# Attention operand stacks gathered by DMA in an eight-layer kernel, with queries and keys made from x

## The chip, the cores and the metric

One Trainium2 chip with 8 cores. Each core runs the same program on its own sequence of 512 tokens by 128 channels, with no traffic between the cores. The metric is the device time in microseconds of the slowest of the 8 cores.

## The reference, cut to what matters

Four blocks of an attention and a feed-forward layer each, all of them with a modulated layer norm in front and a gate behind. The change touches the third and the fourth attention (called attention 2 and attention 3 here, as the kernel's names a2 and a3 do), and the norms ahead of them.

```python
h = layernorm(x) * (1 + ca) + sa                      # in front of every layer; x: [512, 128] on one core
# attention 2: 16 heads of width 8, causal
q, k, v = split(h @ w_qkv + b_qkv)
a2 = softmax(causal(q k^T / sqrt(8))) v ;  x = x + ga * (a2 @ w_out + b_out)
# feed-forward 2: top-2 of 8 low-rank experts over one dense layer (f2); x = x + gb * f2(h)
# attention 3: 8 heads of width 16, not causal, with a layer norm of its own
xn = (h - mean(h)) * rsqrt(var(h) + 1e-5) * gamma + beta
q, k = xn @ Wq + bq, xn @ Wk + bk ;  v = xn @ Wv + bv
a3 = softmax(q k^T / 4) v, summed over groups ;  x = x + ga * a3
# feed-forward 3: picks 64 of 512 tokens, a small attention and a gelu layer on these (f3)
```

## The kernel before, in words

Everything lies with channels on the 128 partitions and the 512 tokens along the free axis. Five engines run programs of their own (`first_pe` and `second_pe` for TensorE, and so on), written out by hand in a fixed order, with semaphores between them. SyncE (SP) issues all loads first, in the order of the dictionary `loads`: positions, constants of the norm, x, columns and a bias row, then the weights. Behind them it waits for f0's end to load `choose` (3 MB), for the second norm's input of half 2 to load the mask, and last it stores the output.

A layer norm (`ln_pe`, `ln_act`, `ln_dve`, lines 376 to 420) works on two halves of 256 tokens: a matmul with a centring matrix (line 386), Square on ScalarE (400), a matmul with 1/128 that makes the mean square (390), Ln and Exp on ScalarE (403, 406), the product with the reciprocal deviation (413) and scale and shift (418) on VectorE. The queries and keys come from its result `h` by a matmul each (1124 and 1125, 1656 and 1657), VectorE adds the bias and scales (1140, 1142, 1692, 1694), and each is cut into three bf16 parts, in turn by ScalarE (1189, 1192) and VectorE (1181, 1184), so that six products of parts give nearly f32 precision. Then the stacks begin.

A stack (`stack`, line 1229) is one tile of 128 partitions in which the parts of one pair of heads (width 8) or one head (width 16) stand below each other, so that one matmul yields all products. It is made by three matmuls of 128x512 with selection matrices `choose`, into bank 6, and written out by ScalarE (1322, 1325). Each attention has 8 stacks of q and 8 of k: 48 matmuls and 16 evictions. The first of them are made ahead of the loop (2 stacks in attention 2, 4 in attention 3), the others inside it, by `next_stack`, when `stack_due` names one for step n.

The loop (`att_pe`, `att_act`, `att_dve`) runs over 32 steps in attention 2 and 16 in attention 3, and some more that drain it. A step n is a tile of 128 queries for a pair p = n // 4. In order, TensorE does in a step: the stack that is due; the transposed scores T of step n - 7 (line 1268), whose exponentials ScalarE makes (1348) and Pool masks in attention 2 (1377); the values' product PV of step n - 9 (1287, f32, four matmuls); for n % 4 = 1 the transposes M of the pair's largest scores (1297), which ScalarE and VectorE (1355, 1411) write as two rows of the stack of q; and the scores S of step n (1311), half by half, each behind the largest score that VectorE found in that bank (1420 or 1423). When a pair's four steps are done, VectorE cuts its largest scores into parts (1432, 1438).

**Fillers.** TensorE is kept busy where it would wait: `warm()` (line 358) issues `WARM[spot]` matmuls of zeros (128x256, line 366), and `spot` counts the calls of `warm()` in the order in which TensorE's program is written out, with no regard to the place of the call. No call is counted while `place["bank"]` is None, that is from step 7 of each attention to its end, and in the inner part of f2. The list has 134 numbers, and before the change there are 134 counted calls:

```python
def warm():
    if place["bank"] is None:
        return
    spot = place["warm"]; place["warm"] += 1
    for _ in range(WARM[spot] if spot < len(WARM) else 0):
        nc.tensor.matmul(ps[place["bank"]][:, 0:256], zerosb[:], zerosb_wide[:], start=True, stop=True)
```

The places of the counted calls from the norm ahead of attention 2 on, counted from 0, as the program before makes them (a number that isn't told is a call of the same part with 0 or few fillers):

```
46-49   norm before attention 2          50 qkv2_pe    51 a2_pe    52 att_pe, before the first stacks
53,59,62  next_stack at steps 0, 3, 4    54-61, 63-70  scores and M of steps 0 to 6 of attention 2
71      before the output product of attention 2 (waits for VectorE's normalised output, line 1444)
72,73   norm (2,1): before the centring matmul of half 0, of half 1     74,75 before its mean squares
76      f2_pe, waits for h      77 before f2's slot rows (line 1518)     78 before f2's spreads (1523)
79-82   norm (2,2)    83,84  norm (2,3): before centring half 0, half 1      85,86 before its mean squares
87      a3_pe, waits for the norm       88 att_pe, before the first stacks of attention 3
89,91,94,97,100,104,108  next_stack at steps 0 to 6     90 and the rest up to 110: scores and M of steps 0 to 6
111     after attention 3, waits for its normalised output     112 between its two rounds of transposes
113,114 norm (2,4): before centring half 0, half 1      115,116 before its mean squares, half 0, half 1
117     f3_pe, waits for h      118 before f3's transposes of the chosen tokens (line 1740)
119,120 between these and f3's q, k, v      121 before lines 1766, 1767     122 before line 1771
123-127 before f3's scores (1776), its transposes (1786) and its values (1795; 126 and 127 half way)
128     before line 1800     129 before 1803     130 before 1806     131 before 1810     132 before 1815     133 before 1819
```

## Time and profile before

| what | us |
|---|---|
| median of 3 runs | 366.29 (365.35 to 371.67) |
| the profiled execution, its own time | 368.69 |
| its span, from first to last instruction, slowest core (core 3) | 367.0 |
| spans of the 8 cores in it | 360.4 to 367.0 |
| busy: PE, DVE, ACT, POOL | 339.2, 214.1, 150.6, 31.0 |
| 547 fillers (line 366) within PE's busy time | 74.1 |

Times of single rows count from the span's start. PE is TensorE, PEld its weight loads, DVE VectorE, ACT ScalarE, SPq SyncE's queue. A row of the timeline reads: start, length, engine, line, operation, output<-inputs with shapes, count, and in brackets the idle time before it with what ended it. Rows of the timeline that stand for several instructions give the time from the first to the last. The profiled execution's own time is 1.7 us over its span.

### The profile page before, as it was taken

The page shows a single profiled execution, that of the slowest core. Times are in us where ns is not written, and L with a number is a line of the kernel's source. Part 1 is how long each engine was busy: PE and PEld are TensorE (multiplying, and loading weights), DVE is VectorE, ACT ScalarE, POOL GpSimd, SP SyncE. Part 2 cuts the span into 40 slices and gives each one's busy share as a digit, 9 for nine tenths or more (in the row PEclk, how much of TensorE's full clock was granted, in tenths as well). Part 3 has the DMA queues.
Part 4 walks back from the last instruction along what each step waited for, and adds up shares of the span by engine and source line. Part 5 has one row for each costly group of instructions (what it writes and reads, how often), then busy time and mean ns, then how long its engine had stood idle before and what let it go on. Part 6 is the DMA issues. An engine that isn't in the chain of part 4 may idle for free.

```text
span 367.0 us, 6108 instructions; the slowest of 8 cores (360.4 to 367.0 us)
## 1 busy us (share of the span) xinstructions
PE 339.2 (92%) x2474; PEld 193.5 (53%) x2474; DVE 214.1 (58%) x559; ACT 150.6 (41%) x259; POOL 31.0 (8%) x62
## 2 busy tenths in 40 slices
PE   6999979999898999999798989999999999998996
PEld 3677668558663564233223643446644222677773
DVE  5644624377565657767863367753557573237763
ACT  2223231446443443566746425222535758330132
POOL 5000000000000016122123000000030000000000
PEclk9999987899998999999989999999999999999999
DMA  7999929100000000000000210000000000000000
GB/s 146 323 300 275 288 78 294 51 2 4 4 1 0 2 0 0 2 0 3 1 0 3 65 51 1 0 0 0 2 0 2 0 0 2 0 3 1 2 0 29
DMA packets 8046, 17.72 MB, mean 48 GB/s; under 512 B 3183, under 2 KB 5713, under 8 KB 7378
## 3 DMA queue, kind: packets, MB, share of 16 engines
q1 hardware_dynamic: 8018, 17.33, 15.8%
q8 instruction: 19, 0.31, 0.4%
q14 instruction: 9, 0.07, 0.1%
HBM read 17.07 MB, written 0.26 MB: 47 GB/s over the span
## 4 chain that ended last, share of the span: by engine, by line
PE 68%; DVE 19%; ACT 6%; issue 3%; DMA 1%; SPq 0%; DVEq 0%
PE banks L1287 8%; PE banks L366 6%; PE banks L1229 6%; PE banks L1311 4%; PE banks L1268 3%; PE banks L386 3%; DVE banks L1420 3%; PE banks L390 2%; PE banks L1504 2%; PE banks L1505 2%; ACT rstd L403 2%; PE banks L562 2%; DVE sq L413 1%; DVE tiles L1411 1%; DMA X<-in_x 1%
## 5 line engine op out<-in xcount | busy, mean ns | idle before, releaser
L366 PE MATMUL banks<-zerosb_wide,zerosb 128*128 128x256 bf16 x547 | 74.1, 283 | 1.3 <-POOL zerosb_wide L2207 1.3
L366 PEld LDWEIGHTS banks<-zerosb_wide,zerosb 128*128 128x128 bf16 x547 | 54.1, 102 | 18.7 <-issue 6.6
L1348 ACT ACTIVATE wide<-banks 128x1024 f32<-128x1024 f32 (+3 forms) x48 | 38.2, 809 | 8.7 <-PE banks L1268 8.4
L1287 PE MATMUL banks<-wide 128*64 128x512 f32 (+3 forms) x192 | 41.1, 518 | 0.5 <-ACT rstd L1332 0.5
L1420 DVE CUSTOM_DVE_ANT_0 banks<-banks,const 128x128 f32<-128x128 f32 (+3 forms) x64 | 30.7, 510 | 10.8 <-PE banks L1311 10.2
L1311 PE MATMUL banks<-tiles 128*128 128x512 bf16 (+4 forms) x96 | 24.6, 336 | 3.7 <-DVE small L1420 3.0
L1229 PE MATMUL banks<-tiles,f 128*128 128x512 bf16 x96 | 25.8, 385 | 2.0 <-DVE tiles L1184 0.9
L1423 DVE TENSOR_REDUCE small<-banks 128x1 f32<-128x512 f32 x32 | 20.5, 684 | 6.4 <-PE banks L1311 6.3
L1311 PEld LDWEIGHTS banks<-tiles 64*128 64x128 bf16 (+1 forms) x96 | 7.4, 94 | 25.8 <-DVE small L1420 12.2
L1268 PE MATMUL banks<-tiles 128*128 128x512 bf16 (+4 forms) x96 | 20.1, 330 | 0.2 <-ACT tiles L1355 0.2
L400 ACT ACTIVATE sq<-banks 128x256 f32<-128x256 f32 x18 | 6.9, 384 | 32.3 <-PE banks L386 32.0
L413 DVE TENSOR_TENSOR sq<-banks,rstd 128x256 f32<-128x256 f32 x18 | 6.8, 420 | 20.2 <-ACT rstd L406 20.2
L1287 PEld LDWEIGHTS banks<-wide 128*64 128x64 f32 x192 | 10.2, 136 | 14.3 <-issue 10.3
L1325 ACT ACTIVATE tiles<-banks,const 128x512 bf16<-128x512 f32 x13 | 8.9, 687 | 20.0 <-PE banks L1229 20.0
L1377 POOL TENSOR_SCALAR_AFFINE_SELECT wide<-wide 128x256 f32<-128x256 f32 x32 | 13.0, 407 | 45.2 <-ACT wide L1348 44.9
L1322 ACT ACTIVATE tiles<-banks 128x512 bf16<-128x512 f32 x16 | 9.6, 597 | 13.0 <-PE banks L1229 13.0
L1229 PEld LDWEIGHTS banks<-tiles,f 128*128 128x128 bf16 x96 | 7.3, 98 | 13.9 <-issue 3.7
L1396 DVE COPY sq<-banks 32x512 f32<-32x512 f32 x8 | 5.5, 685 | 15.1 <-PE banks L1287 15.1
L1268 PEld LDWEIGHTS banks<-tiles 64*128 64x128 bf16 (+1 forms) x96 | 5.9, 95 | 13.7 <-issue 7.0
L1411 DVE CAST tiles<-banks 2x512 bf16<-2x512 f32 x12 | 8.4, 697 | 6.0 <-PE banks L1297 5.9
L390 PE MATMUL banks<-sq,const 128*128 128x256 f32 x36 | 11.7, 456 | 0.1
L386 PE MATMUL banks<-X,const 128*128 128x256 f32 x28 | 9.5, 472 | 2.4 <-DMA X<-in_x 2.3
(455 smaller groups left out, 553.4 us busy)
## 6 DMA issues: line engine op xcount, KB each, us to landing
f<-in_stack_const SPq DMA_DIRECT2D x1, 3072.0 KB, 14.2
f<-in_L_ffn_f SPq DMA_DIRECT2D x1, 2048.0 KB, 16.1
f<-in_f_down SPq DMA_DIRECT2D x1, 2048.0 KB, 21.4
turned<-in_f_turned SPq DMA_DIRECT2D x1, 1728.0 KB, 12.2
wide<-in_wmod SPq DMA_DIRECT2D x1, 1152.0 KB, 9.5
wide<-in_mask SPq DMA_DIRECT2D x1, 1024.0 KB, 5.4
wide<-in_L_attn_Wv SPq DMA_DIRECT2D x1, 512.0 KB
w<-in_L_ffn_w SPq DMA_DIRECT2D x2, 256.0 KB, 11.6
```

The source lines that it names most:

```text
L366: nc.tensor.matmul(ps[place["bank"]][:, 0:256], zerosb[:], zerosb_wide[:], start=True, stop=True)
L386: nc.tensor.matmul(b[v], k("center"), src[:, half_of(v)], start=True, stop=True).then_inc(sem(f"ln_mean{th}"), 1)
L390: nc.tensor.matmul(b[2 + v], mean_m, s[:, half_of(v)], start=True, stop=True).then_inc(sem(f"ln_var{th}"), 1)
L1229: i = nc.tensor.matmul(ps[bank], choose[:, a, j, which, tile_of(width, unit), :], parts[a][which][j], start=(j == 0), stop=(j == 2))
L1268: i = nc.tensor.matmul(banks[:, t_banks(t).start + half, o:T], k_stack[s][r, 128 * j:128 * j + 128], q_stack[s][r, o:T], start=True, stop= ...
L1287: i = nc.tensor.matmul(ps[PV_BANK][64 * half:64 * half + 64, o:T], values[:, c:c + 64], exps[:, ring(v).start + half, o:T], start=v % (ste ...
L1311: nc.tensor.matmul(ps[S_BANK[half]][:, 0:L], q_stack[s][r, 128 * i:128 * i + 128], k_stack[s][r, 0:L], start=True, stop=True, tile_positio ...
L1348: nc.scalar.activation(exps[:, ring(t), o:T], banks[:, t_banks(t), o:T], ACT.Exp).then_inc(sem("att_exp"), 1)
L1377: nc.gpsimd.affine_select(exps[:, ring(t), o:o + 128], exps[:, ring(t), o:o + 128], [[0, 2], [1, 128]], ALU.is_ge, 0.0, base=0, channel_mu ...
L1411: nc.vector.tensor_copy(q_stack[s][96:98, :], ps[X_BANK][96:98, :]).then_inc(sem("att_mrowD"), 1)
L1420: nc.vector.tensor_tensor_reduce(ps[S_BANK[half]][:, 0:L], ps[S_BANK[half]][:, 0:L], k("causal")[:, T - L:T], 1.0, -3.0e38, ALU.add, ALU.m ...
L1423: nc.vector.tensor_reduce(top, ps[S_BANK[half]], AX.X, ALU.max).then_inc(sem("att_max"), 1)
```

## The change

1. Attention 2 builds only the stacks of pairs 0 and 1 by matmul, attention 3 only its first 4 units (`BUILT`); the other 12 stacks of attention 2 and 8 of attention 3 are gathered by DMA. SP writes the parts, each repeated for its slots, to a tensor `image` in DRAM (12 DMAs in attention 2 and 6 in attention 3, three quarters of 2 MB each time), waits until they have landed, and reads the stacks from there (12 and 8 DMAs of 128 KB, one 1 KB row for each partition). The two slots that hold zeros or minus ones are written ahead of time, after f0. TensorE, ScalarE and VectorE wait for a pair's semaphore (`pairs_loaded`) at its first use, pair 2 at step 8.
2. Queries and keys are made from x (attention 3: from h) by weights that are scaled, centred (`qk_fold_pe`: two matmuls of one column and one of 256, in the stage ahead) and evicted early; the products are multiplied by the reciprocal deviation afterwards, and the bias goes into the first part. v still comes from the normalised h.
3. x and the columns come first on SP's queue; the constants of the norm, the positions and the bias row are issued by ScalarE ahead of its first table load.
4. Pool scales the weights (twelve small operations) ahead of its wait for attention 2.
5. The list `WARM` has four numbers changed, at positions 35, 52, 83 and 88, and is 134 numbers long as before; `qkv2_pe` calls `warm()` once, as before, now behind a bias matmul.

The diff, cut to its core:

```diff
-WARM = [12, 0, 0, 0, 8, 7, 8, 16, 0, 2, 0, 9, 0, 0, 8, 0, 0, 0, 7, 0, 0, 0, 6, 0, 0, 0, 0, 6, 0, 0, 0, 6, 0, 0, 0, 19, 0, 6, 4, 9, 0, 0, 0,
-        0, 0, 6, 6, 0, 2, 0, 19, 0, 19, 8, 0, 3, 0, 3, 1, 0, 0, 0, 3, 0, 0, 0, 4, 0, 0, 7, 1, 21, 6, 0, 0, 0, 19, 0, 6, 6, 0, 2, 0, 17, 0,
-        2, 0, 18, 21, 7, 0, 3, 0, 0, 3, 0, 0, 3, 0, 0, 3, 0, 0, 0, 0, 7, 0, 0, 4, 0, 2, 21, 7, 6, 0, 2, 0, 19, 55, 0, 0, 10, 0, 3, 10, 11,
-        0, 0, 5, 4, 14, 5, 5, 5]
+WARM = [12, 0, 0, 0, 8, 7, 8, 16, 0, 2, 0, 9, 0, 0, 8, 0, 0, 0, 7, 0, 0, 0, 6, 0, 0, 0, 0, 6, 0, 0, 0, 6, 0, 0, 0, 13, 0, 6, 4, 9, 0, 0,
+        0, 0, 0, 6, 6, 0, 2, 0, 19, 0, 8, 8, 0, 3, 0, 3, 1, 0, 0, 0, 3, 0, 0, 0, 4, 0, 0, 7, 1, 21, 6, 0, 0, 0, 19, 0, 6, 6, 0, 2, 0, 11,
+        0, 2, 0, 18, 9, 7, 0, 3, 0, 0, 3, 0, 0, 3, 0, 0, 3, 0, 0, 0, 0, 7, 0, 0, 4, 0, 2, 21, 7, 6, 0, 2, 0, 19, 55, 0, 0, 10, 0, 3, 10,
+        11, 0, 0, 5, 4, 14, 5, 5, 5]
...
+BUILT = {HD4: 2, D16: 4}
...
         def stack_due(width, n):
             unit = units_of(width) * (n // 4 + 1) + (n % 4 // 2 if width == 16 else 0)
-            if unit >= 8 or (width == 8 and n % 4 in (1, 2)):
+            if unit >= BUILT[width] or (width == 8 and n % 4 in (1, 2)):
                 return None
             return (n % 2, unit)
...
+        def pairs_sync(sync, width, a):
+            name = ("a2", "a3")[a]
+            order = [(0, 0, "_hi", 1), (1, 0, "_hi", 2), (0, 1, "_mid", 1), (1, 1, "_mid", 2), (0, 2, "_parts", 1), (1, 2, "_parts", 2)]
+            for which, part, made, count in order:
+                sync.wait_ge(sem(name + made), at(name + made, count))
...
+                        sync.dma_start(to[half][:, slots], src[64 * half:64 * half + 64].rearrange("p (o n) -> p o n", o=1).broadcast_to([64, n, 256]))\
+                            .then_inc(sem("image"), 16)
...
+            sync.wait_ge(sem("image"), 16 * (12 if width == 8 else 12 + 6))
+            for p in range(2, 8 if width == 8 else 4):
+                for tile in ((p,) if width == 8 else (p, p + 4)):
+                    for which in range(2):
+                        from_image = image[width][which].rearrange("(s p d) n -> p s d n", s=128 // width, p=8)[tile]
+                        sync.dma_start(u[4 * which + tile // 2].bitcast(I32)[:, 256 * (tile % 2):256 * (tile % 2) + 256], from_image)\
+                            .then_inc(sem("pairs%d" % p), 16)
...
+        def qk_ln_dve(dve, a, th, n, q_bank, k_bank):
...
+            for v in range(2):
+                dve.wait_ge(sem(f"ln_std{th}"), at(f"ln_std{th}", 2 * n - 1 + v))
+                i = nc.vector.tensor_tensor(q_full[:, half_of(v)], ps[q_bank][:, half_of(v)], r[:, half_of(v)], ALU.mult)
...
+            nc.vector.tensor_tensor(k_full, ps[k_bank], r[:], ALU.mult).then_inc(sem(name + "_qk"), 1)
+            for v in range(2):
+                nc.vector.tensor_tensor(s[:, half_of(v)], b[v], r[:, half_of(v)], ALU.mult).then_inc(sem(f"ln_norm{th}"), 1)
...
             ln_pe(pe, 1, 5, x_pass, "x_passed", 1)
+            qk_raw_pe(pe, 0, x_pass[:], 1, 3)
             qkv2_pe(pe)
...
             ln_pe(pe, 2, 2, X2, "ln_x2", 2)
+            qk_fold_pe(pe, 1)
             ln_pe(pe, 2, 3, h2, "ln_h2", 2)
+            qk_raw_pe(pe, 1, h2[:], 0, 1)
             a3_pe(pe)
...
+        loads_act = {
+            "ln_consts_in": [const_part("center", "freq")],
+            "pos_in": [(pos_i, d["positions"])],
+            "bias_in": [(bias_row[:, 0:384], d["bias_row"])],
+        }
```

## Rows read from the trace of the kernel before

**Rows 1.** Spans and clocks of the cores.

```profile
core 1: 360.4 us, clock 0.995
...
core 3: 367.0 us, clock 0.977
```

**Rows 2.** The page, chain that ended last, by engine.

```profile
PE 68%; DVE 19%; ACT 6%; issue 3%; DMA 1%; SPq 0%; DVEq 0%
```

**Rows 3.** Timeline, DVE of core 1, largest scores going out in attention 2.

```profile
152.65 0.19 DVE L1432 CAST max_part<-small 128x8 bf16<-128x8 f32 x1
...
159.90 0.19 DVE L1432 CAST max_part<-small 128x8 bf16<-128x8 f32 x1
...
182.75 0.19 DVE L1432 CAST max_part<-small 128x8 bf16<-128x8 f32 x1
...
188.76 0.18 DVE L1432 CAST max_part<-small 128x8 bf16<-128x8 f32 x1
```

**Rows 4.** Timeline, PE of core 3, attention 3.

```profile
291.29 0.81 PE L1229 MATMUL banks<-tiles,f 128*128 128x512 bf16 x3
...
293.91 0.59 PE L1268 MATMUL banks<-tiles 128*128 128x512 bf16 x2
...
295.89 0.59 PE L1268 MATMUL banks<-tiles 128*128 128x512 bf16 x2
```

**Rows 5.** Timeline, DVE of core 3, attention 3.

```profile
279.74 0.70 DVE L1411 CAST tiles<-banks 2x512 bf16<-2x512 f32 x1 [1.04 <-PE banks L1297]
```

**Rows 6.** Timeline, core 3, from the norm to the first stacks, attention 2.

```profile
129.67 0.76 DVE L413 TENSOR_TENSOR sq<-banks,rstd 128x256 f32<-128x256 f32 x2 [2.11 <-ACT rstd L406]
...
132.43 0.75 DVE L1140 TENSOR_SCALAR sq<-banks,columns 128x512 f32<-128x512 f32 x1 [1.35 <-PE banks L1124]
...
136.05 0.69 DVE L1184 TENSOR_TENSOR tiles<-rstd,tiles 128x512 bf16<-128x512 f32 x1
...
136.80 1.47 PE L1229 MATMUL banks<-tiles,f 128*128 128x512 bf16 x6 [0.44 <-DVE tiles L1184]
```

**Rows 7.** Timeline, core 3, the start.

```profile
0.81 0.38 SPq L2177 DMA_DIRECT2D tiles<-in_positions  x1
...
1.71 0.42 SPq L2177 DMA_DIRECT2D X<-in_x  x1
...
6.32 2.08 PE L386 MATMUL banks<-X,const 128*128 128x256 f32 x4 [2.26 <-DMA X<-in_x]
```

**Rows 8.** DMA issues: KB, us from issue to landing.

```profile
wide<-in_mask SPq DMA_DIRECT2D x1, 1024.0 KB, 5.4
...
w1s<-in_L_ffn_w SPq DMA_DIRECT2D x1, 256.0 KB, 10.8
```

**Rows 9.** Timeline, core 3, last stage (fillers are line 366).

```profile
330.00 6.17 PE L366 MATMUL banks<-zerosb_wide,zerosb 128*128 128x256 bf16 x55
...
337.56 0.66 PE L1740 MATMUL banks<-const,tiles 128*128 128x128 f32 x4 [1.40 <-DVE tiles L1881]
...
345.26 1.00 PE L1771 MATMUL banks<-tiles 128*128 128x64 f32 x8
...
346.48 1.98 PE L1776 MATMUL banks<-wide 128*128 128x512 f32 x4
```

**Rows 10.** Timeline, PE of core 3, three places where fillers arrive.

```profile
207.30 1.13 PE L386 MATMUL banks<-X,const 128*128 128x256 f32 x4
...
219.10 0.41 PE L1518 MATMUL banks<-identb,small 128*64 128x128 bf16 x4 [0.76 <-DVE small L1613]
...
325.09 1.12 PE L390 MATMUL banks<-sq,const 128*128 128x256 f32 x4
```

**Rows 11.** Windows, core 3: busy PE, PEld, DVE, ACT, POOL; then clock, DMA.

```profile
48.00:49.00 1.00, 0.00 (x0) 0.00 (x0) 0.00 (x0) 0.74 (x1) 0.00 (x0) 1.00 0.43 124
...
50.00:51.00 1.00, 1.00 (x24) 1.00 (x22) 0.00 (x0) 0.00 (x0) 0.00 (x0) 0.50 0.09 16
...
53.00:54.00 1.00, 1.00 (x29) 0.91 (x24) 0.19 (x1) 0.85 (x1) 0.00 (x0) 1.00 0.00 0
```

More of the change, by code:

```diff
@@ L94, in constant_table, with slots_of, term_rows @@
     return np.concatenate([np.asarray(v, dtype=np.float32) for v in parts.values()], axis=1), at
-PRODUCTS = ((0, 0, 1, 1, 0, 2), (0, 1, 0, 1, 2, 0))
-STACK_ROWS = {HD4: 64, D16: 128}
-def row_of(width):
-    c = np.arange(STACK_ROWS[width])
-    if width == D16:
-        return np.where(c < 96, c // D16, 6), c % D16
-    return np.where(c < 32, c // HD4, np.where((c >= 34) & (c < 50), 4 + (c - 34) // HD4, 6)), np.where(c < 32, c, c - 34) % HD4
+PRODUCTS = ((0, 0, 0, 1, 1, 2), (0, 1, 2, 0, 1, 0))
+SLOTS = {HD4: (0, 1, 2, 3, 5, 6), D16: (2, 0, 4, 1, 5, 3)}
+MAX_SLOT = {HD4: 4, D16: 6}
+BUILT = {HD4: 2, D16: 4}
+def slots_of(width, which, part):
+    at = sorted(s for s, q in zip(SLOTS[width], PRODUCTS[which]) if q == part)
+    return slice(at[0], at[-1] + 1, at[1] - at[0] if len(at) > 1 else 1)
+def term_rows(width):
+    c = np.arange(8 * width)
+    term = np.full(8, 6)
+    for n, s in enumerate(SLOTS[width]):
+        term[s] = n
+    return term[c // width], c % width
 def bf16_bits(values):
@@ new lines, in qk_inputs, with qk_fold_pe @@
+        def qk_inputs():
+            return ((wqkv2, mod(2, 1), mod(2, 0), 1.0 / np.sqrt(8.0), (vec("bq2"), vec("bk2"))),
+                    (wqk3, vec("L3_attn_gamma"), vec("L3_attn_beta"), 0.25, (vec("L3_attn_bq"), vec("L3_attn_bk"))))
+        def qk_fold_pe(pe, a):
+            weights = (wqkv2, wqk3)[a]
+            pe.wait_ge(sem("qk_scaled"), 4)
+            for which in range(2):
+                i = nc.tensor.matmul(ps[(2, 7)[a]][:, which:which + 1], weights[:, 128 * which:128 * which + 128], qk_shift[a][:, which:which + 1], start=True, stop=True)
+            i.then_inc(sem("qk_b%d" % (a + 2)), 1)
+            nc.tensor.matmul(ps[1][:, 0:256], k("center"), qk_scaled[a], start=True, stop=True).then_inc(sem("qk_w%d" % (a + 2)), 1)
@@ new lines, in qk_parts_act @@
+        def qk_parts_act(act, a, th, n, dst, scale, shift):
+            name = ("a2", "a3")[a]
+            s = (sq, sq2)[th - 1]
+            act.wait_ge(sem("qk_biased"), a + 1)
+            for which in range(2):
+                act.wait_ge(sem(name + "_qk"), at(name + "_qk", which + 1))
+                nc.scalar.activation(parts[a][which][0], (q_full, k_full)[which], ACT.Identity, bias=qk_bias[a][:, which:which + 1]).then_inc(sem(name + "_hi"), 1)
+            for v in range(2):
+                act.wait_ge(sem(f"ln_norm{th}"), at(f"ln_norm{th}", 2 * n - 1 + v))
+                nc.scalar.activation(dst[:, half_of(v)], s[:, half_of(v)], ACT.Identity, scale=scale, bias=shift).then_inc(sem(f"ln_h{th}"), 1)
+            for which in range(2):
+                act.wait_ge(sem(name + "_rest"), at(name + "_rest", which + 1))
+                nc.scalar.activation(parts[a][which][1], (q_full, k_full)[which], ACT.Copy).then_inc(sem(name + "_mid"), 1)
@@ L1203, in stack_due @@
             unit = units_of(width) * (n // 4 + 1) + (n % 4 // 2 if width == 16 else 0)
-            if unit >= 8 or (width == 8 and n % 4 in (1, 2)):
+            if unit >= BUILT[width] or (width == 8 and n % 4 in (1, 2)):
                 return None
             return (n % 2, unit)
-        def built(width, n):
-            return sum(1 for e in range(n + 1) if stack_due(width, e) is not None) + 2 * units_of(width)
         def t_banks(t):
@@ L1223, in att_pe @@
             causal = width == 8
-            steps, sb_, pb = steps_of(width), 32 * a, 8 * a
+            steps, sb_, pb, st0 = steps_of(width), 32 * a, 8 * a, 4 * a
             def stack(which, unit, bank):
                 for j in range(3):
-                    i = nc.tensor.matmul(ps[bank], choose[:, a, j, which, tile_of(width, unit), :], parts[a][which][j], start=(j == 0), stop=(j == 2))
+                    i = nc.tensor.matmul(ps[bank], choose[:, j, which, 2 * a + unit, :], parts[a][which][j], start=(j == 0), stop=(j == 2))
                 i.then_inc(sem("att_st"), 1)
@@ L2020, in first_act @@
             ln_act(act, 1, 4)
+            qk_fold_act(act, 0)
             f1_act(act)
@@ L2195, in _ @@
         def _(act):
+            for group, copies in loads_act.items():
+                for dst, src in copies:
+                    act.dma_start(dst, src).then_inc(sem(group), 16)
             log_exp_tables()
```

181 lines of the change are left out of this document (115 added, 66 removed), and 2 rows, old and new, of the table SHARED.

## The prediction

> **What bounds the kernel now.** I read the cores first: core 3 spans 367.0 us at a mean clock of 0.977, core 1 360.4 at 0.995 [rows 1]. The same program therefore loses 6.6 us where 0.018 of the clock is missing; 0.018 of 367 us are 6.6 us of full clock, so what TensorE loses to its lower level comes out on the path, one for one. The chain that ended last agrees: 68% of the span is TensorE, 19% VectorE [rows 2]. TensorE's program is in order, and so everything put into it ahead of a critical matmul counts, fillers too. The sum below is made against the profiled execution (368.69, of which 367.0 is span); the runs' median is 366.29, 2.4 lower.
>
> **Part 1, the stacks out of the loops.** Attention 2 drops 36 matmuls. How long a pair takes without them stands in the trace: core 1 cuts a pair's largest scores at 152.65 and 159.90, 7.25 us apart, with two stacks between, and at 182.75 and 188.76, 6.01 apart, where none is left to build [rows 3]. That is 1.24 a pair; five pairs (2 to 6) give 6.2. Pair 1 has VectorE as its limit already and gives 0.3: 6.5. From both sides: 5.0, if VectorE keeps more of it, and 12 x 0.64 = 7.7 (the price of a stack in [rows 4]), if each stack's slot returned whole; I stay at the row, since the stack-free pair is the very case. What is late next is VectorE's scores.
> Attention 3 drops 24 matmuls. Step 11, with a stack, takes 291.29 to 293.91 = 2.62; step 12, without, 293.91 to 295.89 = 1.98 [rows 4]; steps 9 to 11 give 3 x 0.64 = 1.9. Earlier, VectorE waits 1.04 us for the M transposes behind a stack and 7 fillers [rows 5]: 1.0. The other stacks of steps 4 to 8 would be 4 x 0.64 = 2.6, of which I give half to VectorE's own pace: 1.3. Together 4.2; bounds 3 and 8 x 0.64 = 5.1.
> ScalarE's 20 evictions were beside TensorE and give nothing by themselves.
>
> **Part 2, queries and keys from x.** Between the first product of the norm at 129.67 and the first stack at 136.80 lie 7.13 us [rows 6], and in attention 3 it is the same to 0.01. Afterwards q and k are already in PSUM when the deviation is ready, and VectorE's queue sets the pace: two half products 0.76, k 0.69, two norm halves 0.76, two sums with bias at 0.75, two differences at 0.69 [rows 6], together 5.1, with gaps 5.4. Gain 1.75 in each attention, bounds 1.0 and 2.0. The folding (two one-column products and one of 256 columns, 0.9 us) stands where TensorE waits for a norm, paid for by 6 fewer fillers; without that cover it would cost 0.9. v comes later by 1.5 us, but its spreading by Pool is needed only at step 9.
>
> **Part 3, the start.** x is issued at 1.71 behind two others and could go at 0.81; TensorE waits for it until 6.32 [rows 7]. Gain 0.9 if the issue decides, 0.45 if the bytes do (the constants, which were issued 0.45 ahead of x, still compete with it); I take 0.7. The Trainium skill (DMA: Bandwidth & Descriptors, section Issuing engines are not separate DMA queues) says that issuing from several engines saves only the time to issue; by that rule it would be at most the 0.9 of the rows.
>
> **Part 4, the images.** The first stack starts at 136.80 on core 3 [rows 6]; pair 2's largest scores are cut near 158 there (152.65 on core 1 [rows 3], which runs 5.5 us ahead), one pair of 6 to 7 us after step 8, so step 8 is near 151, and with the gains about 13 us behind the last part. Attention 3 has more room. SP then issues its last writes (0.4 each), waits, and issues reads. The mask's 1 MB lands 5.4 us after its issue, while 256 KB in 256-byte pieces took 10.8 [rows 8]. With 1 KB rows I take the former rate: writes landed 4 us after the last part, pair 2 some 4 us later. That is hidden, at 0; at the slow row's rate 1.5 MB would take tens of us and stop both loops, if the cover is gone. The mask waits for the second norm of half 2 anyway. The same page of the Trainium skill (section Anatomy of one DMA) puts a fixed cost of about 2 us on each DMA, most of it the wait for the write's completion; two trips would be 4 us by it, still within the 13.
>
> Gains: 6.5 + 4.2 + 3.5 + 0.7 = 14.9.
>
> **Part 5, the fillers, which I hold for decisive.** `warm()` numbers its calls. Attention 2 no longer calls `next_stack` at step 4 (call 62), attention 3 no longer at steps 4, 5 and 6 (calls 100, 104, 108); no call is added. The list keeps its 134 numbers, and its four edits stand at the old positions. So from call 62 on every number goes to the place behind the one meant for it: one place late up to attention 3's step 4, then two, three and, from its step 6 on, four. The number of place p goes to p + 1, later p + 4. A filler costs 6.17 / 55 = 0.112 us [rows 9] unless TensorE waited there anyway. Place by place:
> - Ahead of the norm (2,1), 21 instead of 6, then 6 instead of 0 between its halves; the first centring matmul starts at 207.30 right behind x [rows 10]: 1.4 + 0.6 = 2.0.
> - Ahead of f2's slot rows, 19 instead of 0, where TensorE sat idle 0.76 [rows 10]: 2.1 - 0.8 = 1.3.
> - Between the halves of the norms (2,2) and (2,3), 6 and 11: 0.6 + 1.1 = 1.7.
> - Attention 3: 18 before its first stacks where 9 were meant, 0.8; 7 between its first late stack and its first scores, and 2 more before, 0.9: 1.7.
> - Norm (2,4): 21 and 7 ahead of its mean squares (325.09 [rows 10]) instead of 2 and 0: 2.8.
> - f3: the 55 stood where TensorE waited from 330.0 to 337.56 for VectorE [rows 9] and cost nothing. Now they stand in front of line 1771 (345.26), whose successor at 346.48 is on the path [rows 9]: 6.1. Also 19 for 10 ahead of line 1766, 0.8, and 3, 10 and 11 ahead of the values and lines 1800 and 1803, 1.6: together 8.5.
> Sum at full clock 18.0; bounds 14, if more of it falls into waits, and 20.
>
> **The clock.** Where the numbers went from, TensorE now waits without work, for at least the time of the missing fillers: 2.2 us after attention 2 (21 to 1), 2.1 before f2 (19 to 0), 2.0 before attention 3's v (18 to 0), 2.4 after attention 3 (21 to 0), and from 330.0 to 337.56 in f3 (55 to 0). On core 3 the windows show TensorE idle for the whole microsecond of 48 to 49 at a granted clock of 1.00, then 0.50, that is 1.2 instead of 2.4 GHz, at 50 to 51, and 1.00 again by 53 [rows 11]. What the lower level costs: four passes of a centring matmul take 2.08 us at the start [rows 7] and 1.13 in the warm norm [rows 10], 1.84 times as much. For the 7.5 us gap I count on it: the 3 us of work from line 1740 on take 2.4 more. For the other four I take 1 us each: half of the some 4 us between the rows at 1.00 would be 2, and some gaps leave the clock alone. Together 6.4; bounds 2 and 15 (no gap but f3's answered; every gap answered at 2 to 3 us, as the slowest of 8 cores counts).
>
> **Sum.** 368.69 - 14.9 + 18.0 + 6.4 = 378.2; on the median's footing 366.29 + 9.5 = 375.8, and I say **376.0**.
>
> **The rivals.**
> - A, the other side: the fillers are a matter of idle time after all, because the stages behind attention 2 wait for VectorE and ScalarE, and the clock holds. Then the 14.9 remain: 351 to 354, faster. For it: most of the 547 fillers before cost nothing. Against it: the 55 cannot be absorbed, since line 1771 was ready with 0 us to spare and its successor is on the path; that alone is 6.1. It decides only if the displaced numbers cost less than 7.6 in all. Chance 0.1, and that only for the part with more than 2%.
> - B, half of it: fillers at 14 to 16, the clock answers only in f3, and the stacks return their 7.7 and 5.1. Then 366.29 - 17 + 14 + 2.4 to 366.29 - 15 + 16 + 2.4: 366 to 370, no difference that can be told. Chance 0.25.
> - C, images late: the reads land after step 8, and TensorE, ScalarE and VectorE stand. For it: 18 DMAs wait on one another, all 8 cores at once; against it: 13 us of room and 1 MB in 5.4 us. With 5 us of stall in each attention 376 + 10 = 386. Chance 0.07.
> - D, the clock stays low through most of f2 and f3, where the matmuls between the gaps are short: another 8 us, 384. Chance 0.1.
> My own forecast has 0.48.
> A measurement of this kernel can tell about 2% (7.3 us) from no change. Above 373.6: forecast nearly whole, C and D, 0.62. Within: B and the low end of the forecast, 0.27. Below 359: 0.11. The range takes B's 366 and D's 384 with a little room: 366 to 385.
>
> **What would show it.** Right: 3, 10 and 55 fillers at other lines than before, the 55 between lines 1767 and 1771; TensorE idle for 7 us ahead of line 1740 and its matmuls there twice as long, with a granted clock under 1.00; pairs of attention 2 at 6.0 us; first stack 5.4 us after the norm's deviation; line 386's first matmul near 5.6 us on core 3; no wait for a DMA at step 8 of either attention; 483 fillers in all. Attention 2's end some 9 us earlier than before, all of it lost again by f3's end. Wrong: if the 55 cost under 3 us, if the loops gain under 8 us together, or if a wait for `pairs` shows up, the sum was right only by chance.

## The result, and the profile after

The changed kernel takes 387.29 us (median of 4 runs, 383.42 to 408.41) against 366.17 beside it; the ratio is 1.050, 95% interval 1.041 to 1.059. Two of the four runs (388.59 and 408.41) were slow ones, in which some cores show a still lower clock, and the ratio leaves these out. On the footing of 366.2 the ratio is 384.5 us, 18.3 above before, where I had 9.7. The median lies 2 us over my range's upper end of 385, the ratio's value just inside it.

Every core has grown, and every core's clock has dropped (before: 360.4 to 367.0 us at 0.976 to 0.995; two of them in [rows 1]):

```profile
core 2: 377.1 us, clock 0.944
...
core 4: 373.5 us, clock 0.962
...
core 6: 381.7 us, clock 0.922
```

The shares of the chain that ended last have hardly moved [rows 2], but 12% of it are now fillers, where before it was 6%. The page's chain, by engine and by line (L386 is the filler):

```profile
PE 69%; DVE 19%; ACT 6%; issue 4%; DMA 1%; DVEq 0%; ACTq 0%
PE banks L386 12%; PE banks L1392 8%; PE banks L1419 4%; DVE banks L1530 3%; PE banks L406 3%; PE banks L1373 2%; PE banks L410 2%; PE banks L1337 2%; DVE small L1533 2%; PE banks L1614 2%; PE banks L1615 2%; PE banks L582 1%; DVE tiles L1521 1%; PE banks L1852 1%; DVE sq L433 1%
```

The chain in order of time (core 6; start, length, engine, output, line, count) shows which fillers: the displaced 21 behind attention 2, the 19 in f2, the 18 of attention 3, the 21 ahead of norm (2,4), and in f3 the 19 and the 55.

```profile
197.93 3.10 PE banks L386 x21
...
215.83 2.07 PE banks L386 x19
...
264.23 3.63 PE banks L386 x18
...
325.39 2.52 PE banks L386 x21
...
349.58 2.08 PE banks L386 x19
351.88 6.00 PE banks L386 x55
```

The timeline of PE on core 2, last stage, is the counterpart of [rows 9]. Line 1843 is line 1740 of before, 1874 is 1771, 1879 is 1776.

```profile
336.05 1.11 PE L1843 MATMUL banks<-const,tiles 128*128 128x128 f32 x4 [7.41 <-DVE tiles L1984]
336.95 2.04 PE L1846 MATMUL banks<-wide,tiles 128*128 128x137 f32 x8
...
344.87 2.24 PE L386 MATMUL banks<-zerosb_wide,zerosb 128*128 128x256 bf16 x19
346.94 0.27 PE L1869 MATMUL banks<-const,tiles 128*128 128x128 f32 x1
347.05 0.27 PE L1870 MATMUL banks<-const,tiles 128*128 128x128 f32 x1
347.17 6.16 PE L386 MATMUL banks<-zerosb_wide,zerosb 128*128 128x256 bf16 x55
353.17 1.00 PE L1874 MATMUL banks<-tiles 128*128 128x64 f32 x8
354.01 1.94 PE L1879 MATMUL banks<-wide 128*128 128x512 f32 x4
```

Three things are to be seen: a wait of 7.41 us in which TensorE runs nothing, the first product behind it at 1.11 us instead of 0.66, and 55 fillers between two steps that used to stand 1.2 us apart. The windows of the same core (busy PE, PEld, DVE, ACT, POOL; then clock, DMA share, GB/s) say what the wait does to the clock, as in [rows 11]:

```profile
335.00:336.00 1.00, 0.00 (x0) 0.00 (x0) 0.95 (x3) 0.00 (x0) 0.00 (x0) 0.50 0.00 0
...
340.00:341.00 1.00, 1.00 (x7) 1.00 (x6) 0.29 (x1) 0.39 (x2) 0.00 (x0) 0.50 0.00 0
```

The change's own parts do work. On the same core, DVE: the norm's product starts at 122.57, and the stacks start at 127.77, 5.20 us later (7.13 before, [rows 6]). At the start the first centring product runs at 4.97 and now waits for the constants, no longer for x [rows 7].

```profile
122.57 0.76 DVE L1022 TENSOR_TENSOR tiles<-banks,rstd 128x256 f32<-128x256 f32 x2 [2.15 <-PE banks L1012]
```

```profile
4.97 1.10 PE L406 MATMUL banks<-X,const 128*128 128x256 f32 x4 [0.91 <-DMA const<-in_const]
...
127.77 1.47 PE L1337 MATMUL banks<-tiles,f 128*128 128x512 bf16 x6
```

### The profile page after: what moved, and what is told of

The parts are those of the page before. It is cut to its first block, busy times and chain, and to the rows that moved or that the text cites. A ratio compares the mean times of both kernels' runs of the same rounds, so it can differ in the third digit from the quotient of the medians.

```text
span 381.7 us, 5931 instructions; the slowest of 8 cores (373.5 to 381.7 us)
## 1 busy us (share of the span) xinstructions
PE 329.1 (86%) x2356; PEld 189.3 (50%) x2362; DVE 210.9 (55%) x559; ACT 142.7 (37%) x245; POOL 33.6 (9%) x74
## 4 chain that ended last, share of the span: by engine, by line
PE 69%; DVE 19%; ACT 6%; issue 4%; DMA 1%; DVEq 0%; ACTq 0%
PE banks L386 12%; PE banks L1392 8%; PE banks L1419 4%; DVE banks L1530 3%; PE banks L406 3%; PE banks L1373 2%; PE banks L410 2%; PE banks L1337 2%; DVE small L1533 2%; PE banks L1614 2%; PE banks L1615 2%; PE banks L582 1%; DVE tiles L1521 1%; PE banks L1852 1%; DVE sq L433 1%
## 5 line engine op out<-in xcount | busy, mean ns | idle before, releaser
L386 PE MATMUL banks<-zerosb_wide,zerosb 128*128 128x256 bf16 x483 | 68.1, 289 | 1.3 <-POOL zerosb_wide L2333 1.3
L386 PEld LDWEIGHTS banks<-zerosb_wide,zerosb 128*128 128x128 bf16 x483 | 48.9, 104 | 19.4 <-issue 7.4
L1392 PE MATMUL banks<-wide 128*64 128x512 f32 (+3 forms) x192 | 43.6, 545 | 0.5 <-ACT rstd L1440 0.5
L1419 PE MATMUL banks<-tiles 128*128 128x512 bf16 (+4 forms) x95 | 27.2, 354 | 8.9 <-DVE small L1530 6.8
L1373 PE MATMUL banks<-tiles 128*128 128x512 bf16 (+4 forms) x95 | 22.3, 351 | 0.4 <-ACT tiles L1464 0.2
L433 DVE TENSOR_TENSOR sq<-banks,rstd 128x256 f32<-128x256 f32 x14 | 5.3, 419 | 20.8 <-ACT rstd L426 20.6
L1464 ACT ACTIVATE tiles<-banks 2x512 bf16<-2x512 f32 x12 | 7.1, 588 | 10.5 <-PE banks L1403 10.3
L1475 POOL TENSOR_TENSOR wide<-state,const 128x1024 f32<-128x1024 f32 x2 | 4.7, 2358 | 70.4 <-ACT state L1236 70.4
L423 ACT ACTIVATE rstd<-banks,const 128x256 f32<-128x256 f32 x18 | 8.4, 474 | 6.5 <-PE banks L410 6.3
L1699 ACT ACTIVATE wide<-banks 128x512 f32<-128x512 f32 x8 | 4.8, 597 | 12.2 <-PE banks L1615 12.2
```

The lines of the kernel that those rows point to most:

```text
L433: nc.vector.tensor_tensor(s[:, half_of(v)], b[v], r[:, half_of(v)], ALU.mult).then_inc(sem(f"ln_norm{th}"), 1)
L1373: i = nc.tensor.matmul(banks[:, t_banks(t).start + half, o:T], k_stack[s][r, 128 * j:128 * j + 128], q_stack[s][r, o:T], start=True, stop= ...
L1392: i = nc.tensor.matmul(ps[PV_BANK][64 * half:64 * half + 64, o:T], values[:, c:c + 64], exps[:, ring(v).start + half, o:T], start=v % (ste ...
L1419: nc.tensor.matmul(ps[S_BANK[half]][:, 0:L], q_stack[s][r, 128 * i:128 * i + 128], k_stack[s][r, 0:L], start=True, stop=True, tile_positio ...
```

## The experiments

My theory was: the change itself gains some 15 us, the displaced list of fillers loses more, partly as work, partly by the clock. The rivals: the clock falls because the new structure leaves TensorE idle in attention 2, or the gathering and folding are slow themselves. "Place" is the number of a call as the kernel before counts them; edits of the list are written place by place. One per cent of the kernel before is 3.66 us. All ratios are against the kernel before; gains and losses below are differences of ratios times 3.66. The 95% intervals of two runs together leave some 2.5 to 4 us either way on such a difference, so smaller differences are read from the stretches of the timeline, each from one profiled execution.

**1. The list aligned.**

```diff
 # places 62, 100, 104, 108: their calls no longer exist
-..., 3, 1, 0, 0, 0, 3, 0, 0, 0, 4, ...   (places 57 to 66; 134 numbers in all)
+..., 3, 1, 0, 0, 0, 0, 0, 0, 4, ...      (the 3 of place 62 is out, like those of 100, 104, 108; 130 in all)
```

> The changed kernel with the fillers' list cut by the four numbers whose calls no longer exist (places 62, 100, 104 and 108), so that every number is back at the place it was meant for; nothing else differs. Theory 1, the displaced fillers are what makes the change slower: 387 less the whole loss, since the parts of the change itself gain: first norm, heads and loops 10 to 15 us by the forecast, some of it kept back by VectorE, so 353 to 360 us, the granted clock of all cores back above 0.97, and the stretch from the norm (2,1) to the end no longer than before. Theory 2, the clock falls because the change leaves TensorE less work in attention 2 (36 stack matmuls and 12 fillers gone), whatever the list's order: 370 to 385 us, with the granted clock still low in the loops. Theory 3, the moved DMAs and the folding are themselves slow: attention 2 and 3 no shorter than before, 366 to 372.

Measured: 354.83 us, ratio 0.970 (0.964 to 0.976), 11.0 us better than before. The same change with each number at its place is faster than both kernels. Theory 1 holds, the rivals fall: six of the eight cores are back at 0.976 to 0.995, the other two at 0.966 and 0.956.

**2. The displacement alone, in the kernel before.**

```diff
 # kernel before, place by place, the numbers that the changed kernel issues
-71: 21   72: 6    76: 19   77: 0    87: 18   111: 21   115: 2    118: 55   122: 0
+71: 1    72: 21   76: 0    77: 19   87: 0    111: 0    115: 21   118: 0    122: 55
...
```

> The kernel before, stacks by matmul and all, with nothing changed but its list of fillers: the numbers as the changed kernel issues them, place by place (displaced by one from call 62 on, by two, three and four from attention 3 on), with 0 at the four places that the changed kernel lacks. Theory 1: the displacement alone costs what I forecast for the fillers and the clock, 18 + 6, or more, since the measured kernel was 11 us worse than the forecast: 385 to 400 us. Theory 2 (the loss belongs to the new structure, which lets TensorE idle in attention 2): 366 to 374.

The kernel that ran keeps the old numbers 3, 3, 0 and 4 at those four places, not 0: 10 fillers more, at most 1.1 us. It also takes over the changed list's 13 and 8 at places 35 and 52, 17 fillers fewer than before. Measured: 394.84, ratio 1.079 (1.073 to 1.086): 29.0 us lost, in a kernel that has neither images nor folding. From the aligned to the changed kernel it is 1.050 - 0.970 = 29.3. The two agree within their intervals, so the loss belongs to the list.

**3. Only f3's numbers restored.**

```diff
 # changed kernel
-117: 6    118: 0    121: 19   122: 55   123: 0   124: 0    125: 10
+117: 19   118: 55   121: 10   122: 0    123: 3   124: 10   125: 11
...
```

> The changed kernel with the numbers of the last stage alone (f3, calls 117 to 133 of the old count) back at their places; everything ahead of it still displaced. By the forecast's terms 8.5 us of fillers and 2.4 us of clock come back: 387 - 11 = 376. If the trace of the changed kernel is right in showing 9 us between the scores' line and the values, and 3 more ahead, lost there: 372 to 376. If the clock of f3 falls because of what stands ahead of it, and the 55 were mostly absorbed: over 382.

Measured: 373.31, ratio 1.023 (1.016 to 1.030): 9.8 us back by the ratios, 14 by the medians; the forecast's 10.9 lies between. The stretches of the table below give 11.6 us for f3.

**4. All stacks by matmul again.**

```diff
-BUILT = {HD4: 2, D16: 4}
+BUILT = {HD4: 8, D16: 8}
...
-            pairs_sync(sync, 8, 0)
```

> The changed kernel with all 16 stacks of each attention made by matmul again, no image and no gathering; queries and keys from x, the new start and the four edited numbers stay. The four calls are back too, so that the changed list fits place by place. Against the first kernel of this call (stacks by DMA, numbers aligned) it tells what the stacks out of the loops are worth: by the forecast 10.7 us (bounds 8 to 12.8), so some 10 us slower than that one. Against the kernel before it tells what heads and start are worth: by the forecast 3.5 + 0.7 = 4.2 us, so 362. If TensorE's clock falls without the stacks' work, this kernel is as fast as the first one or faster.

Measured: 360.98, ratio 0.988 (0.981 to 0.994). The gathering is worth 0.988 - 0.970 = 6.5 us (10.7 forecast), heads and start 4.5 (4.2 forecast). The four calls that come back bring their 10 fillers with them, at most 1.1 us of the 6.5. By the stretches of the two profiled executions the loops themselves differ by more, 4.1 us in attention 2 and 4.2 in attention 3.

**5 and 6. Holes alone, extra fillers alone.** With A the aligned and D the displaced number of a place:

```diff
-A
+min(A, D)      (holes only, 263 fillers)
...
-A
+max(A, D)      (extras only, 722 fillers)
```

> The aligned kernel (0.970 of before, 354.8) with each place's number lowered to what the displaced list gives it, where that is less, and raised nowhere: 263 fillers instead of 502. TensorE has no work added, only waits left empty, so whatever it costs above the aligned kernel is the lower clock. Theory 1, fillers and clock apart as in my forecast (clock 6.4): 361. Theory 2, the clock is the larger half of the 32 us that lie between the aligned and the changed kernel: 367 to 372. Theory 3, empty waits cost nothing: 355, and the granted clock as in the aligned kernel.

> The aligned kernel with each place's number raised to what the displaced list gives it, where that is more, and lowered nowhere: 722 fillers instead of 502. No wait is emptied, so the clock should hold, and what it costs is the time of fillers in front of work. Theory 1, my forecast's 18.0 us for the fillers (bounds 14 to 20): 373. Theory 2, the larger part of the loss is the clock: 362 to 367. If fillers at full clock are all in the way: 220 x 0.107 = 23.5 us, 378.

Measured: holes alone 361.88, ratio 0.989 (0.984 to 0.995), 7.1 us; extras alone 370.99, ratio 1.012 (1.006 to 1.018), 15.3 us. Each is near its term of the forecast, 6.4 for the clock and 18.0 (14 to 20) for the fillers. But 7.1 + 15.3 = 22.4, and the two together cost 29.3. The remaining 7 us, to about 5 either way by the four intervals, come only with both. By the eight cores' mean spans it is 6.8 for the holes, 18.2 for the extras and 29.8 for both, which leaves 4.8. The table shows where; it gives stretches of TensorE's timeline between two first products, mean of the eight cores of one profiled execution each, in us:

```
stretch                             before  aligned  holes  extras  changed
attention 2, first stack to output   68.5    64.9    66.3    64.5    65.8
output product to f2's logits         6.5     6.5     6.5     8.6     9.9
f2's logits to slot rows              7.1     7.1     7.9     8.3    11.4
f2's end to first stack, attention 3 16.4    14.5    14.5    17.6    19.0
attention 3's loop                   52.0    47.7    48.6    49.1    48.4
attention 3's end to f3's start      10.4    10.4    11.9    13.3    15.2
f3: line 1740 to line 1776            8.9     8.9    11.3    15.5    17.9
f3: line 1776 to its end             16.1    16.1    16.4    17.3    18.8
```

Between f2's logits and slot rows, holes cost 0.9 and extras 1.2, and both together 4.3. Between the output product and f2's logits it is 0, 2.1 and 3.5. These two stretches hold 3.6 us of the surcharge. An empty wait with fillers behind it is not enough for one, though: in f3, from line 1740 to line 1776, holes cost 2.4, extras 6.6 and both 9.0, which is the plain sum.

The sum of 7.1 for the clock is near my 6.4 partly by luck. Of its terms f3's came out (2.4 us). Of the four waits at 1 us each, the table shows 0 behind attention 2, 0.9 in f2, 0 ahead of attention 3 and 1.5 behind it; another 1.4 and 0.9 came inside the two loops, where I had counted nothing.

**7. The 55 alone.**

```diff
-118: 55   122: 0
+118: 0    122: 55
```

> The aligned kernel with one exchange in its list: the 55 and the 0 of calls 118 and 122 change places, so that the 55 stand in front of line 1771 of before (the chosen tokens' q and k) and the wait in front of line 1740 is empty. By my forecast 6.1 + 2.4 = 8.5 us: 363. The last kernel's stages say 5.6 for the 55 and 2.5 to 3.1 for the slow matmuls behind the empty wait: 363 too. If the clock is held by what surrounds it: 360.5. If the 55 are absorbed: under 358.

Measured: 360.36, ratio 0.984 (0.979 to 0.990): 5.3 us by the ratio, 7.9 by the eight cores' means in the profiled execution. PE of core 4 shows both terms:

```profile
317.99 1.12 PE L1843 MATMUL banks<-const,tiles 128*128 128x128 f32 x4 [7.40 <-DVE tiles L1984]
...
327.34 0.33 PE L1869 MATMUL banks<-const,tiles 128*128 128x128 f32 x1
...
327.61 6.17 PE L386 MATMUL banks<-zerosb_wide,zerosb 128*128 128x256 bf16 x55
...
334.78 1.88 PE L1879 MATMUL banks<-wide 128*128 128x512 f32 x4
```

From 317.99 to 327.34 it takes 9.35 us, in the aligned kernel 7.43: 1.9 for the clock (2.4 forecast). From 327.34 to 334.78 it takes 7.44 instead of 1.48: 6.0 for the fillers (6.1 forecast). The whole is thus 7.9 on this core; the ratio's 5.3 has 2.9 us either way, so the two do not contradict each other.

**8. The old start.**

```diff
-        loads_act = {"ln_consts_in": ..., "pos_in": ..., "bias_in": ...}
+            "pos_in": [(pos_i, d["positions"])],
+            "ln_consts_in": [const_part("center", "freq")],
             "x_in": [(X[:], d["x"])],
```

> The aligned kernel with part 3 undone: positions and norm constants first on SyncE's queue, then x, columns and bias row as before, nothing issued by ScalarE. By the forecast 0.7 us slower (0.45 to 0.9): 355.5. By the traces of the first centring matmul (6.07 and 6.32 against 4.4 to 4.7): 1.6 us slower, 356.4. If a later transfer sets the pace behind the first norm: no difference.

Measured: 354.55, ratio 0.968 (0.963 to 0.973), against 0.970 with the new start: undecided, and no sign of a gain. In the mean of eight cores the first centring product starts at 4.63 with the new start and at 5.90 with the old, f0's logits at 29.81 and 30.44, and the last product at 344.24 and 343.96. The first product gained 1.3 us, half of it (0.63) reached f0, and nothing of it is seen at the end.

**9 and 10. Two tunings of the aligned list.**

```diff
-35: 13   52: 8    83: 11   88: 9
+35: 19   52: 19   83: 17   88: 21
```

> The aligned kernel (0.970 of before) with the four numbers that the change edited set back to the old ones: 19, 19, 17 and 21 fillers at places 35, 52, 83 and 88 instead of 13, 8, 11 and 9, 35 more in all. If the cuts only make room for the folding and for the earlier stacks: place 52 stands in front of the first stacks (11 fillers, 1.2 us) and place 88 likewise in attention 3 (12 fillers, 1.3 us), so 2.5 us slower, with places 35 and 83 another 1.3 at most: 0.977 to 0.981. If these fillers stand in waits: 0.970. If they hold the clock in the first part: under 0.968.

Measured: 356.70, ratio 0.974 (0.970 to 0.978), 1.4 us above the aligned kernel with intervals that overlap, and under the forecast of 0.977 to 0.981. The stretches decide more: from f2's end to attention 3's first stack 16.2 instead of 14.5, from f1's logits to attention 2's first stack 28.4 instead of 27.4 (medians of the eight cores). Two of the four cuts stood on the path. (In the profiled executions of runs 9, 10 and 11, cores 0 to 3 also show a granted clock of 0.81 for 5 to 8 us in f2, which no other run has; f2 is 0.4 to 0.6 us longer there in the mean of eight cores.)

```diff
-64: 0   65: 0
+64: 7   65: 3
```

> The aligned kernel with 7 and 3 fillers more in step 4 of attention 2, ahead of its two scores, where TensorE waits 0.87 and 0.35 us for VectorE since the stack's matmuls have gone. On five of the eight cores the clock fell to 1.2 GHz for 3 to 8 us between 136 and 150 us of the aligned kernel's trace. Theory 1, the emptied step is what lowers it: no core shows it any more there, and the slowest core gains up to 2 us: 0.965. Theory 2, the fall depends on something else: same as the aligned kernel, 0.970.

Measured: 353.97, ratio 0.968 (0.963 to 0.972): not told apart from 0.970. Three cores still drop near 140 us, instead of five, and attention 2's loop takes 64.9 us as before. Theory 1 is not shown, and the count itself says little: with the aligned numbers it is five cores in runs 1 and 7, three in run 8 and all eight in run 12. Only the two ends stand out. With fewer fillers in the loop's first steps (run 5) the clock is at 0.50 on all eight cores for 10.2 us between 136 and 151 us, and with more (run 6) on none. What sets off that fall is open.

**11. The images' cover.**

```diff
+                for where in (image, second):
...
-            sync.wait_ge(sem("image"), 16 * (12 if width == 8 else 12 + 6))
+            sync.wait_ge(sem("image"), 16 * (24 if width == 8 else 24 + 12))
```

> The aligned kernel in which SyncE writes every part to a second tensor in DRAM as well before it reads the stacks: 12 more writes in attention 2, 6 in attention 3, nobody reads them. It measures the cover of the gathering. By my forecast (reads landed 8 us after the last part, some 13 us of room) 12 more issues of 0.6 us, 7 us, would overrun by 2 us: 0.975, with a wait for pair 2 at step 8. By the trace of the aligned kernel (reads issued 6 us after the last part, landed some 5 later, step 8 some 13 after it) the overrun is 5 us in attention 2: 0.984. If the gathering has room to spare: 0.970.

Measured: 361.34, ratio 0.987 (0.982 to 0.992), 6.2 us. SyncE's queue on core 2 of the aligned kernel, and then the same queue and PE with the writes doubled:

```profile
123.83 7.94 SPq L1313 DMA_DIRECT2D image<-tiles  x12
133.24 7.65 SPq L1323 DMA_DIRECT2D tiles<-image  x12
```

```profile
140.85 8.66 SPq L1325 DMA_DIRECT2D tiles<-image  x12
...
144.15 0.29 PE L1421 MATMUL banks<-tiles 64*128 64x128 bf16 x2 [3.75 <-DMA tiles<-image]
```

The reads come 7.6 us later, step 8 is due at 144.15 - 3.75 = 140.4, and pair 2 lands 3.3 us after the first read. So with the reads at 133.24 pair 2 is there at 136.5, 3.9 us ahead of step 8. The gathering was hidden, as forecast, in all eight cores of the aligned and of the changed kernel (no wait for an image), but with 4 us to spare, not 5 (13 of room less two trips of 4). In attention 3 the doubled writes lengthen the loop by 3.1 us, so its room is not large either; I had called it larger than attention 2's.

**12. Hole and extras together, in one place.**

```diff
-71: 21   72: 6    73: 0   76: 19   77: 0    78: 6
+71: 1    72: 21   73: 6   76: 0    77: 19   78: 0
```

> The aligned kernel with the displaced numbers at places 71 to 78 alone, from the wait ahead of attention 2's output product to f2's spreads: 1, 21, 6, 0, 0, 0, 19, 0 instead of 21, 6, 0, 0, 0, 19, 0, 6. In the changed kernel these two stretches (output product to f2's logits, logits to slot rows) were 3.5 and 4.3 us longer than in the aligned one, mean of eight cores; with the holes alone 0 and 0.9, with the extra fillers alone 2.1 and 1.2, together 4.2. Theory 1, hole and extra fillers make each other dearer right here (the extra fillers and the products after them run at the lower clock that the empty waits bring): 7 to 8 us in these stretches, about 0.990. Theory 2, the two add up, and the rest in the changed kernel came from what stands ahead of place 71: 4.2 us, 0.981. After f2 no difference in either.

Measured: 361.60, ratio 0.986 (0.982 to 0.990), 5.8 us. The two stretches are 9.3 and 11.6 us long, 7.4 more than in the aligned kernel, where the parts alone cost 4.2. By the stretches theory 1 holds: the surcharge arises on the spot. The ratio alone could not tell, since 5.8 has 2.5 us either way and lies between the theories' 0.981 and 0.990. PE of core 2 with the holes alone:

```profile
200.25 1.03 PE L1604 MATMUL banks<-columns,h 128*128 128x8 f32 x8 [2.46 <-DVE h L438]
201.13 1.10 PE L1606 MATMUL banks<-h,turned 128*128 128x512 f32 x2
202.07 1.71 PE L1607 MATMUL banks<-h,turned 128*128 128x512 f32 x2
203.58 1.91 PE L1610 MATMUL banks<-h,turned 128*128 128x512 f32 x2
```

and with holes and extras:

```profile
194.71 2.07 PE L1562 MATMUL banks<-sq,wout 128*128 128x512 f32 x2 [2.53 <-DVE sq L1554]
196.58 2.96 PE L386 MATMUL banks<-zerosb_wide,zerosb 128*128 128x256 bf16 x21
...
204.70 1.85 PE L1604 MATMUL banks<-columns,h 128*128 128x8 f32 x8 [2.46 <-DVE h L438]
206.40 2.05 PE L1606 MATMUL banks<-h,turned 128*128 128x512 f32 x2
208.25 1.91 PE L1607 MATMUL banks<-h,turned 128*128 128x512 f32 x2
209.95 1.67 PE L1610 MATMUL banks<-h,turned 128*128 128x512 f32 x2
```

The same wait of 2.46 us is followed by slow products in both, and for longer in the second. On all eight cores the granted clock stays at 0.50 in f2 for 3.4 us with holes alone and for 6.8 with both (in the changed kernel on seven, and for 3.4 on core 4). Behind the wait of 2.53 us ahead of the output product the clock falls on no core with holes alone, but on four of the eight in run 12, core 2 among them (2.07 us instead of 1.13 for the product): on these the stretch to f2's logits takes 10.0 to 10.2 us, on the other four 8.6, which is what the extra fillers cost by themselves. So the surcharge is a lower clock for longer, or in more places. Why the answer to equal waits differs when fillers stand behind them is not settled by these runs.

## Why the prediction was right and where it was wrong

The cause (the displaced list) and the sign were right; the size was 8.6 us short, and one step of the mechanism failed. Forecast: gains 14.9, fillers 18.0, clock 6.4. Measured by the ratios: gains 11.0, fillers 15.3, clock 7.1, and 7 us for a term that the sum did not have. By the eight cores' mean spans it is 14.0, 18.2, 6.8 and 4.8, and the whole is 15.8. In order:

**The loops of attention 2: 6.5 forecast, 3.7 to 4.1 measured.** This term was mis-sized. I took the pair between 182.75 and 188.76 of [rows 3] as the case without stacks. The largest scores going out on DVE of core 2, aligned kernel, where no pair behind the second has a stack:

```profile
147.24 0.19 DVE L1542 CAST max_part<-small 128x8 bf16<-128x8 f32 x1
...
153.63 0.19 DVE L1542 CAST max_part<-small 128x8 bf16<-128x8 f32 x1
...
166.41 0.18 DVE L1542 CAST max_part<-small 128x8 bf16<-128x8 f32 x1
...
175.16 0.22 DVE L1542 CAST max_part<-small 128x8 bf16<-128x8 f32 x1
...
181.20 0.19 DVE L1542 CAST max_part<-small 128x8 bf16<-128x8 f32 x1
```

A pair in the middle takes 6.39, not 6.01; four of them gain 7.25 - 6.39 = 0.86 each, 3.4. The fifth takes 8.75 here and 8.35 before on core 1, but the clock is at 0.50 for 3.4 us of it here and not there. At the full clock, on core 2 of run 6 (stacks gathered too) and on core 4 of run 7, it takes 7.48. Core 2 of run 6:

```profile
167.49 0.19 DVE L1542 CAST max_part<-small 128x8 bf16<-128x8 f32 x1
...
174.97 0.19 DVE L1542 CAST max_part<-small 128x8 bf16<-128x8 f32 x1
```

So it gained 0.87 like the others, and the five give 4.3. With pair 1's 0.3 that is 4.6: from the first stack to the output product, core 1 of the kernel before takes 67.7 us and core 2 of run 6 63.1, both without a fall of the clock. What is missing from there to the measured 3.7 is the clock, which falls near 140 us on five cores and in the fifth pair on all eight in the aligned kernel, against none and five before. The last pair takes 6.04 as it did before. It is shorter than the rest with stacks or without, and so it was no row for them. My lower bound of 5.0 was too high as well.

**Attention 3: 4.2 forecast, 4.2 measured** (51.95 with the stacks, 47.74 without, eight-core means).

**Heads: 1.75 each forecast, 1.9 to 2.1 and 1.8 measured** (first stack 5.20 us behind the norm's product where I had 5.4). **Start: 0.7 forecast**, 1.3 at the first product, nothing that a run of the whole can tell. The Trainium skill (DMA: Bandwidth & Descriptors, section Issuing engines are not separate DMA queues) says that a second issuing engine saves time to issue and no more. Here the 1.3 us at the first product are more than the 0.9 by which x was issued earlier; it now waits for the constants on ScalarE's queue. No run shows where the other 0.4 came from.

**Images: hidden, as forecast.** The room was 3.9 us in attention 2, and less than assumed in attention 3. SyncE's issues took 0.66 us each, where I had 0.4. On core 2 of the aligned kernel the last writes (64 KB) landed 2.1 us after their issue and pair 2 3.3 us after the first read, 5.4 in all, where I had counted 8. The 2 us for each DMA that I took from the Trainium skill (DMA: Bandwidth & Descriptors, section Anatomy of one DMA) is stated there for DMAs issued by GpSimd; for these, issued by SyncE, the two trips came to more than the 4 us worked out from it.

**Fillers: 18.0 forecast, 15.3 measured by the ratio and 18.2 by the means.** The largest item, the 55 at 6.1, came out at 6.0. Three items were counted too low by my own price (15, 9 and 9 fillers more as 1.4, 0.8 and 0.8 us); at 0.112 each the sum would have been 18.7.

**The clock: 6.4 forecast, 7.1 measured, and 7 more (4.8 by the means) together with the fillers.** This is the step that failed: I added the fillers at full clock to the clock's loss at unchanged work. In run 12, behind the wait ahead of attention 2's output product, 21 fillers took 2.96 us on core 2 (2.46 at the full clock), and f2's products behind the next wait ran slow for twice as long. That is near rival D, the clock low for longer through f2 and f3, at 384, to which I gave 0.1; but the surcharge stood in the stretches ahead of f2's slot rows and not in f3's first part, and no run shows that short matmuls had to do with it, as I had put it.

**"One for one" was wrong too.** I read from two cores of [rows 1] that what TensorE loses to its lower level comes out on the path. A third core of the same view has the clock of core 3 and is 3.3 us shorter:

```profile
core 2: 363.7 us, clock 0.977
```

With the holes alone core 2 has a clock of 0.937 over 356.2 us, 22.4 us of full clock missing; the aligned kernel's core 2 misses 0.005 of 347.0, 1.7. It lost 20.7 more and was 9.2 us longer. The Trainium skill (TensorE: Matmul & The Clock Gate, section Terms) puts the penalty at the throttled time multiplied by the missing share of the clock; here that is an upper bound. 5.1 of the 20.7 us lay in attention 2's loop (10.2 us at 0.50 from 137.4 on), which grew by 2.2 on this core, with VectorE keeping the pace of its pairs.

**Of "what would show it"**: 483 fillers, the 55 between the two lines, the empty 7 us with slow products behind it on all eight cores, and no wait for `pairs` came as said. Pairs took 6.4 instead of 6.0, the first centring product came at 4.4 to 5.0 instead of 5.6. Attention 2 ended 7.5 us earlier (mean of eight), where I had 9, and f3's last step came 15.8 later. One sign that I had named for being wrong did come: the loops were to gain 8 us together at least, and in the changed kernel they gained 2.8 and 3.5, in the aligned one 3.7 and 4.2. By my own measure the time was met in part by chance: the gains were too high and a loss was missing.

Rival A had no part: the fillers were not absorbed. Rival B, half of it, is refuted by run 2, and C by the missing waits.

What stays open: the spread between slowest core and mean. In the profiled executions the aligned kernel is 14.0 us ahead of the kernel before by the eight cores' mean, by the ratio of whole runs 11.0; the first drops of the clock, near 12, 46 and 140 us, fall on other cores in each execution, and the slowest core of the aligned kernel, core 5, is the one with the lowest clock, 0.956. No run shows what picks the cores.

## What to carry to other kernels

Whatever counts its calls by position must be checked by position after every edit: four deleted calls turned a gain of 3% into a loss of 5%. A list of filler work has two prices, work in front of the path and emptied waits, and they may not add up: measure hole and extra together. And where a pace without some piece of work is read from a trace, take it from the middle of the loop or from several places, with the clock at the same level in both; the last round of a pipeline is a different case.

## What the runs showed of the hardware that I had not expected

- An emptied wait of 2.46 us in f2 was followed by a granted clock of 0.50 on all eight cores, for 3.4 us in run 5 and for 6.8 in run 12, where the fillers had been moved behind the wait in front of it. A wait of 2.53 us ahead of the output product was followed by it on no core in run 5 and on four in run 12.
- A low clock in a stage that another engine paces costs only a part of what TensorE loses: 10.2 us at 0.50 in attention 2's loop, 5.1 us of full clock, made it 2.2 us longer on core 2 of run 5. A shorter fall is not free either: 3.4 us at 0.50 in the fifth pair took that pair from 7.48 to 8.75 us.
- The fall of the clock inside the loop near 140 us comes on three to eight cores with the same aligned numbers (runs 1, 7, 8 and 12), on none with more fillers in the loop's first steps (run 6), and on all eight for 10.2 us with fewer (run 5). It is not tied to the one step that I filled.
- A doubled gathering shows its wait on time: in attention 2, 12 more writes of 64 to 192 KB moved the reads by 7.6 us, about as long as it takes SyncE to issue them (0.66 each), so the issuing and not the bytes set the pace.
